# Normalised rows split inside the attention stage, column phases stored apart, and 64-column tiles in the last convolution of a two-layer convolution and attention kernel

## The edit

Preparation: only the first two slabs of x are normalised and split; the other slabs' normalised parts are no longer written to DRAM. x is loaded in halves, and all four group norms' coefficients are still made here. Attention stage: each slab's rows of raw x are loaded into `x_rows`, normalised and rounded to the high part by ScalarE, and VectorE subtracts for the low part; the work ahead for the two spare slabs is gone. The values and the local result are stored with each row's columns in four phases (104 columns with the padding). Depthwise stage: phases are read in runs of 26 neighbouring elements; `o_in` is no longer split into two float16 parts but goes to TensorE as float32 with a float32 `vpool`, so the terms are one float32 and two float16 ones. Last stage: the fusing 1x1 is no longer part of the weights. Both branches give 64 channels; each takes one half of TensorE's columns. The channels' high and low parts lie on the two halves of the partitions of `z`, put there by DMA in eight pieces an image, so a tap takes two products. ScalarE and VectorE split the branches' result, and three products with `wf` fuse it. The 1x1 convolution's products are also cut in 64-column halves. Loops of this stage are unrolled.

The diff, cut to its core; a line of "..." marks what is left out:

```diff
-        y_hi_d = nc.dram_tensor("y_hi_d", (SLABS + 2, P, SLAB), F16, kind="Internal").ap()
-        y_lo_d = nc.dram_tensor("y_lo_d", (SLABS + 2, P, SLAB), F16, kind="Internal").ap()
-        attn_d = nc.dram_tensor("attn_d", (B, C, H, W), F32, kind="Internal").ap()
-        local_d = nc.dram_tensor("local_d", (B, C, H, W), F32, kind="Internal").ap()
+        attn_d = nc.dram_tensor("attn_d", (B, C, H, WQ), F32, kind="Internal").ap()
+        local_d = nc.dram_tensor("local_d", (B, C, H, WQ), F32, kind="Internal").ap()
...
-        vpool = tile(top, "vpool", [H, P], F16)
+        vpool = tile(top, "vpool", [H, P], F32)
...
-        w1_hi = [tile(top, f"w1_hi{i}", [P, TAPS, P], F16) for i in range(2)]
-        w1_lo = [tile(top, f"w1_lo{i}", [P, TAPS, P], F16) for i in range(2)]
+        ws_hi = tile(top, "ws_hi", [P, TAPS, PIX], F16)
+        ws_lo = tile(top, "ws_lo", [P, TAPS, PIX], F16)
+        wf_hi = tile(top, "wf_hi", [P, P], F16)
+        wf_lo = tile(top, "wf_lo", [P, P], F16)
+        eye2 = tile(top, "eye2", [P, PIX], F16)
...
+        slab_hi = [tile(mid, f"slab_hi{i}", [P, WS + 2, WP], F16) for i in range(2)]
+        slab_lo = [tile(mid, f"slab_lo{i}", [P, WS + 2, WP], F16) for i in range(2)]
...
-                    sp.dma_start(xb[b % 3][:], x[b].rearrange("c h w -> c (h w)")).then_inc(s_x[b % 3], 16)
-
-                load_x(0)
-                sp.wait_ge(s_w, LOADED)
-                load_x(1)
-                sp.wait_ge(s_used, 1)
-                load_x(2)
-                for b in range(B):
                     for i in range(2):
-                        sp.wait_ge(s_ylo, 2 * b + i + 1)
-                        rows_ = slice(b * ROWS + i * (ROWS // 2), b * ROWS + (i + 1) * (ROWS // 2))
-                        for part, dst in ((y_hi, y_hi_d), (y_lo, y_lo_d)):
-                            sp.dma_start(dst[rows_].rearrange("s c n -> c s n"),
-                                         ap(part[i], YH * WP, 0, P, 0, [[WS * WP, ROWS // 2], [1, SLAB]])
-                                         ).then_inc(s_stored[i], 16)
-                        if i == 1 and b + 3 < B:
-                            load_x(b + 3)
-                for i in range(2):
-                    sp.wait_ge(s_stored[i], 32 * B)
+                        half = slice(i * (HW // 2), (i + 1) * (HW // 2))
+                        sp.dma_start(xb[b % 3][:, half], x[b].rearrange("c h w -> c (h w)")[:, half]).then_inc(s_x[2 * b + i], 16)
+
+                for b in range(3):
+                    load_x(b)
+                sp.wait_ge(s_ylo, 2)
+                load_x(3)
...
-                def norm(b, i):
-
-                    act.wait_ge(s_coef, b + 1)
-                    rows_ = image(b, i * YR, YR if i == 0 else H - YR)
-                    act.activation(rows_, rows_, ACT.Identity, bias=gn[:, b, 8:9], scale=gn[:, b, 7:8]).then_inc(s_nrm, 1)
-
-                def y_hi_part(b, i):
-                    act.wait_ge(s_nrm, 2 * b + i + 1)
+                def normalise_first():
+
+                    act.wait_ge(s_coef, 1)
+                    rows_ = xb[0][:, 0:FIRST * W]
+                    act.activation(rows_, rows_, ACT.Identity, bias=gn[:, 0, 8:9], scale=gn[:, 0, 7:8]).then_inc(s_nrm, 1)
+                    act.wait_ge(s_nrm, 1)
                     act.wait_ge(s_zero, BORDERS)
-                    if b:
-                        act.wait_ge(s_stored[i], 32 * b)
-                    act.activation(inner(y_hi, i), image(b, i * (H - YR), YR), ACT.Copy).then_inc(s_yhi, 1)
+                    for k in range(2):
+                        act.activation(inner(slab_hi, k), first_rows(k), ACT.Copy).then_inc(s_yhi, 1)
...
-                for i in range(2):
-                    norm(0, i)
-                    y_hi_part(0, i)
-                root(1)
-                for i in range(2):
-                    norm(1, i)
-                y_hi_part(1, 0)
-                root(2)
-                for i in range(2):
-                    norm(2, i)
-                y_hi_part(1, 1)
-                y_hi_part(2, 0)
-                root(3)
-                y_hi_part(2, 1)
-                for i in range(2):
-                    norm(3, i)
-                    y_hi_part(3, i)
...
-                def load(row, i):
-                    for part, src in ((slab_hi, y_hi_d), (slab_lo, y_lo_d)):
-                        sp.dma_start(part[i][:].rearrange("p a b -> p (a b)"),
-                                     src[bass.ds(row, 1)].rearrange("s c n -> (s c) n")).then_inc(s_slab[i], 16)
+                def load(k):
+
+                    if k > 2:
+                        sp.wait_ge(s_slo, k - 2)
+                    (b, j), (r0, r1) = divmod(k, ROWS), slab_rows(k)
+                    sp.dma_start(x_rows[:, r0:r1].rearrange("p a b -> p (a b)"),
+                                 x[b, :, WS * j - 1 + r0:WS * j - 1 + r1].rearrange("c h w -> c (h w)")).then_inc(s_slab, 16)
...
-                            mm = pe.matmul(ps_1[1][PIX * par:PIX * par + PIX, k * PIX:(k + 1) * PIX], o_n[g][:, k, :],
-                                           ident[:, PIX * par:PIX * par + PIX], start=True, stop=True)
+                            out = ps_1[1][PIX * par:PIX * par + PIX, 0:3 * PIX].rearrange(
+                                "p (f r w g) -> p w r g f", f=PH, r=WS, w=3)[:, k]
+                            mm = pe.matmul(out, o_n[g][:, k, :], ident[:, PIX * par:PIX * par + PIX], start=True, stop=True)
...
+                def split_rows(k, w):
+
+                    (b, _), (r0, r1) = divmod(k, ROWS), slab_rows(k)
+                    rows_ = x_rows[:, r0:r1]
+                    if w == 1:
+                        act.wait_ge(s_slab, 16 * (k - 1))
+                        act.activation(rows_, rows_, ACT.Identity, bias=gn[:, b, 8:9], scale=gn[:, b, 7:8]).then_inc(s_snorm, 1)
+                    if w == 2:
+                        act.wait_ge(s_snorm, k - 1)
+
+                        act.wait_ge(s_proj, 7 * (2 * k - 2))
+                        act.activation(inner(slab_hi, k), rows_, ACT.Copy).then_inc(s_shi, 1)
...
+                def split_rows(k):
+
+                    dve.wait_ge(s_shi, k - 1)
+                    r0, r1 = slab_rows(k)
+                    dve.tensor_tensor(inner(slab_lo, k), x_rows[:, r0:r1], inner(slab_hi, k),
+                                      ALU.subtract).then_inc(s_slo, 1)
...
-                    terms = ((vpool, o_hi), (vpool, o_lo), (flip, r_hi), (flip, r_lo))
+                    terms = ((vpool, o_in[j]), (flip, r_hi), (flip, r_lo))
                     for r in range(H // BR):
                         if past(n):
                             pe.wait_ge(c_mlo, CG * n - CG + r + 1)
                         for k, (place, rows_) in enumerate(terms):
                             for ph in range(PH):
                                 out = ps_m[r][ph * Q:(ph + 1) * Q, 0:MN].rearrange("p (k g) -> p k g", g=WG)
-                                src = ap(rows_, CB * WQ, 0, H, ph, [[WQ, CB], [PH, WG]])
-                                mm = pe.matmul(out, place[:, r * Q:(r + 1) * Q], src, start=(k == 0), stop=(k == 3))
+                                src = ap(rows_, CB * WQ, 0, H, ph * WG, [[WQ, CB], [1, WG]])
+                                mm = pe.matmul(out, place[:, r * Q:(r + 1) * Q], src, start=(k == 0), stop=(k == 2))
...
-                    dve.tensor_tensor(sum2[:], o_in[j][:, :, 0:WQ - 2], o_in[j][:, :, 1:WQ - 1], ALU.add).then_inc(c_sum2, 1)
+                    dve.tensor_tensor(groups(sum2, 0, 3, 0, WG), groups(o_in[j], 0, 3, 0, WG), groups(o_in[j], 1, 3, 0, WG),
+                                      ALU.add)
+                    dve.tensor_tensor(groups(sum2, 3, 1, 0, WG - 1), groups(o_in[j], 3, 1, 0, WG - 1),
+                                      groups(o_in[j], 0, 1, 1, WG - 1), ALU.add).then_inc(c_sum2, 1)
...
-                    dve.wait_ge(c_ohi, n + 1)
-                    dve.tensor_tensor(o_lo[:], o_in[j][:], o_hi[:], ALU.subtract).then_inc(c_olo, 1)
                     dve.wait_ge(c_rhi, n + 1)
-                    dve.tensor_tensor(r_lo[:, :, PADL:PADL + W + 1], r_sum[:], r_hi[:, :, PADL:PADL + W + 1],
-                                      ALU.subtract).then_inc(c_rlo, 1)
+                    dve.tensor_tensor(r_lo[:], r_sum[:], r_hi[:], ALU.subtract).then_inc(c_rlo, 1)
...
+                def place(p, k):
+
+                    n = PIECES * p + k
+                    sp.wait_ge(f_zhi, n + 1)
+                    sp.wait_ge(f_zlo, n + 1)
+                    if p == 0 and k == 0:
+                        sp.wait_ge(f_zero, BORDERS)
+                    if p:
+                        sp.wait_ge(f_y, GROUPS * (p - 1) + min(GROUPS, 3 * k + 4))
+                    at = slice(1 + k * ZR, 1 + (k + 1) * ZR)
+                    for src, half, plane, dst in ((zs_hi, 0, 0, 0), (zs_lo, 0, 0, PIX), (zs_hi, PIX, 1, PIX), (zs_lo, PIX, 1, 0)):
```

(194 more changed lines are left out.)

497 lines of the change are left out of this document (258 added, 239 removed).

## What the kernel has to compute

```python
# x: (4, 128, 96, 96) float32; all convolutions have stride 1
x = x + L0(_gn(x)); x = x + L1(_gn(x))          # _gn: group norm, 32 groups of 4 channels

# L0
local = bn(conv1x1(x, w_local2)) + bn(conv3x3(x, w_local1))
q, k, v = windows(conv1x1(x, w_qkv))             # 8x8 windows, 16 heads of 8 channels
attn = softmax(einsum('wnid,wnjd->wnij', q, k) * scale + bias)
out = einsum('wnij,wnjd->wnid', attn, v)         # back to (B, C, H, W)
ax = avgpool(reflect_pad(out, bottom=1), 8, 1)   # over 8 rows
ay = avgpool(reflect_pad(out, right=1), 1, 8)    # over 8 columns
out = ax + ay + local
out = depthwise8x8(reflect_pad(out, 1, 1), w_dw) # one 8x8 filter per channel
out = conv1x1(bn(out), w_pw)

# L1, G = 64
x1, x2 = x[:, :64], x[:, 64:]
kern = w_k * (mean(x1)[:, :, None] * w_kernel + b_kernel) + b_k      # 9 taps per image and channel
y_res = depthwise3x3(x1, kern)
y_stat = conv3x3(x2, w_static) + b_static        # 64 -> 64 channels
out = einsum('nchw,oc->nohw', concat([y_res, y_stat], 1), w_fuse) + b_fuse
```

## Baseline

| | |
|---|---|
| median of 3 runs | 2866.7 us (2864.6 to 2869.44) |
| profiled execution | 2867.72 us, span 2865.9 us |
| TensorE matmul (PE) | 2550.4 us busy, 89% |
| TensorE weight load (PEld) | 1471.8 us, 51% |
| VectorE (DVE) | 2097.7 us, 73% |
| ScalarE (ACT) | 1585.5 us, 55% |
| GpSimd (POOL) | 949.5 us, 33% |
| DMA | 370.38 MB, HBM read 140.88 MB, written 100.59 MB |

### Profiler output for the unedited kernel

The page is one execution under the profiler, slowest core; times in us unless marked ns, Lnnn a source line. Parts: engine busy times, 40 slices in busy tenths (PEclk is TensorE's granted clock), DMA queues, the critical chain, the costliest instruction groups (busy, mean ns, idle before and its releaser), DMA issues. The chain is left out here.

```text
span 2865.9 us, 75327 instructions
## 1 busy us (share of the span) xinstructions
PE 2550.4 (89%) x29719; PEld 1471.8 (51%) x29719; DVE 2097.7 (73%) x3714; ACT 1585.5 (55%) x2916; POOL 949.5 (33%) x890
## 2 busy tenths in 40 slices
PE   1029999999999999999999999959999967999999
PEld 1015555555555555555555555524444433555555
DVE  5747777777777777777777777779999946656541
ACT  3525666666666666666666666635555534434331
POOL 2014444444444444444444444422322321000000
PEclk9999999999999999999999999979999987999999
DMA  7743444444444444444444444476767643343411
GB/s 247 280 161 91 117 114 111 110 110 116 117 123 116 110 110 118 115 112 110 110 114 117 120 122 110 110 167 173 184 174 179 169 141 124 101 144 107 122 44 45
DMA packets 288432, 370.38 MB, mean 129 GB/s; under 512 B 177889, under 2 KB 254625, under 8 KB 287073
## 3 DMA queue, kind: packets, MB, share of 16 engines
q1 hardware_dynamic: 283152, 362.25, 48.2%
q10 hardware_dynamic: 4560, 2.48, 0.4%
q0 software_dynamic: 384, 1.00, 0.1%
HBM read 140.88 MB, written 100.59 MB: 84 GB/s over the span
## 5 line engine op out<-in xcount | busy, mean ns | idle before, releaser
L922 POOL TENSOR_TENSOR p_lo<-p,p_hi 128x512 f16<-128x512 f32 x576 | 678.4, 1178 | 901.3 <-ACT p_hi L869 648.7
L868 ACT ACTIVATE p<-ps 128x512 f32<-128x512 f32 x576 | 344.6, 598 | 137.8 <-PE ps L756 135.1
L989 DVE TENSOR_REDUCE mx<-ps 128x8 f32<-128x512 f32 x582 | 392.4, 689 | 15.4 <-PE ps L725 6.4
L869 ACT ACTIVATE p_hi<-ps 128x512 f16<-128x512 f32 x576 | 341.6, 593 | 0.0
L969 DVE TENSOR_TENSOR v_lo<-ps_p,v_hi 64x192 f16<-64x192 f32 x392 | 146.4, 373 | 206.0 <-ACT v_hi L858 200.3
L668 PE MATMUL ps_l<-slab_hi,wl_hi 128*128 128x384 f16 x882 | 294.0, 333 | 0.0
L1480 PE MATMUL ps_c<-z_hi,w_hi 128*128 128x384 f16 (+1 forms) x864 | 283.2, 328 | 11.6 <-DVE z_lo L1672 11.6
L669 PE MATMUL ps_l<-slab_lo,wl_hi 128*128 128x384 f16 x882 | 292.9, 332 | 0.0
L670 PE MATMUL ps_l<-slab_hi,wl_lo 128*128 128x384 f16 x882 | 292.9, 332 | 0.0
L1482 PE MATMUL ps_c<-z_hi,w_lo 128*128 128x384 f16 (+1 forms) x864 | 282.7, 327 | 0.0
L1481 PE MATMUL ps_c<-z_lo,w_hi 128*128 128x384 f16 (+1 forms) x864 | 282.7, 327 | 0.0
(11 more groups left out here) (182 smaller groups left out, 6113.6 us busy)
## 6 DMA issues: line engine op xcount, KB each, us to landing
qblk<-qblk SPq DMA_DIRECT2D x194, 384.0 KB, 5.2
kz_hi<-k_hi SPq DMA_DIRECT2D x194, 96.0 KB, 2.6
xb<-in_x SPq DMA_DIRECT2D x4, 4608.0 KB, 16.3
local_d<-loc SPq DMA_DIRECT2D x48, 384.0 KB, 5.1
attn_d<-o_t SPq DMA_DIRECT2D x48, 384.0 KB, 5.6
o_in<-attn_d SPq DMA_DIRECT2D x128, 144.0 KB, 4.1
l_in<-local_d SPq DMA_DIRECT2D x128, 144.0 KB, 4.0
taps<-in_bands SPq DMA_DIRECT2D x32, 576.0 KB, 5.4
```

The lines of the kernel that those rows point to most:

```text
L868: act.activation(p32[w % SLOTS][:], ps_2[w % 2][:], ACT.Exp)
L869: act.activation(p_hi[w % SLOTS][:], ps_2[w % 2][:], ACT.Exp).then_inc(s_exp, 1)
L922: pool.tensor_tensor(p_lo[w % SLOTS][:], p32[w % SLOTS][:], p_hi[w % SLOTS][:], ALU.subtract).then_inc(s_plo, 1)
L989: dve.tensor_reduce(mx[:, w * HALF:(w + 1) * HALF], ps_1[w % 2][:].rearrange("p (h j) -> p h j", h=HALF), AX.X, ALU.max).then_inc(s_max, 1)
```

## Measured

The edit saved 5.1% of the run time.

| | before | after |
|---|---|---|
| median | 2867.73 us (2864.6 to 2869.44) | 2722.36 us (2719.86 to 2723.43) |
| ratio, 95% interval | | 0.9493 [0.9477, 0.9509] |
| span of the profiled execution | 2865.9 us | 2721.6 us |
| PE busy | 2550.4 us | 2418.3 us |
| DVE busy | 2097.7 us | 2142.0 us |

A forecast was written before the change was run, and what follows sets the result against it. Four stages run in sequence: TensorE bounds the last and attention stages, VectorE the depthwise stage, DMA of x and slabs the preparation. Gains 85 + 60 + 35 = 180 us give 2687 us, 8 times in 10 between 2620 and 2750 us.

The forecast's parts named there:

- The term of the last stage: Last stage, paced by TensorE alone: 21 slots instead of 27 a group, 94 us in 96 groups, counted as 85 us gained.
- that of the depthwise stage: Depthwise stage: VectorE loses `o_lo`, 1.88 us of a 13.3 us chunk; estimated gain 1.1 us a chunk, 35 us in all.
- that of the preparation: Preparation: without the slabs only 19 MB of x are left; TensorE starts near 115 us instead of 179 us, 60 us gained.
- the attention stage, put at nothing: Attention stage, TensorE's: ends some 10 us earlier without the spare slabs, and the splits beside it take that back.
- The prediction's strongest way to slower: Last stage: branches' tiles run one after another, 42 slots a group, 235 us more, 3007 us; slower given 0.04.
- the new work fits beside TensorE: Last stage: VectorE and ScalarE gain a split each, about 0.6 us a group, which still fits beside.
- VectorE is full and what is taken from it is gained: Depthwise stage: VectorE is full at 13.3 us a chunk; removing `o_lo` was estimated to gain 1.1 us a chunk, 35 us.

## Looking back

### Why the time fell inside the range although two large terms did not come

The prediction said 2687 us in a range of 2620 to 2750 us; the kernel took 2722.36 us, ratio 0.9493 [0.9477, 0.9509]. The direction and the range held. It forecast 180 us of gain and 145 us came: the last stage and the preparation gave most, as forecast. The term of the last stage was 25.4 us too large, that of the depthwise stage 20.5 us and that of the preparation 3.7 us; 13.6 us from the attention stage, put at nothing, made up for a part.

**The main cause, the last stage.** The largest part of the gain is less work on TensorE here: a group of four rows takes 21 slots of 0.163 us instead of 27. The prediction made 94 us of this in 96 groups and entered 85 us. The stretch from the first 3x3 product to the end fell from 466.1 to 406.5 us, 59.6 us. That 64-column tiles of different branches run side by side was right: they start in pairs every 0.16 us, and with the order changed so that all products of one branch come before all of the other, the same products took 135 us more (2857.55 us), and a group 5.14 us instead of 3.42 us where TensorE waited for nothing. The prediction's strongest way to slower, in which the branches' tiles run one after another, did not come true.

**The step that failed there** was that the new work fits beside TensorE. The arithmetic did: VectorE is 132 of 160 us busy from 2340 us on. What the prediction didn't price is the order of one DMA queue. The changed kernel copies each image's normalised rows into `z` in eight pieces, on the queue that also loads a later image's 4.7 MB of x, and twice that load goes out just ahead of pieces that are needed at once. A piece then landed 16.2 us after its issue, ScalarE waited 15.19 us for a buffer ahead of the branches' split, and TensorE stood still for 7.93 and 12.76 us and came back at 1.2 GHz (slots of 0.32 us). With x loaded in eighths behind the pieces the kernel took 2700.09 us, ratio 0.9418 [0.9402, 0.9434], and the stretch 385.6 us: 80.5 us of gain, near the 85 us. The page "DMA: Bandwidth & Descriptors" of the Trainium skill, section "Two DMAs through the same engine are not ordered", says that within one queue of one DMA engine descriptors start in order; the trace agrees, with 16.2 us of landing behind the big load, which itself took 17.0 us, and at most 5.7 us without. The other 13 us of the 94 were not isolated; 8.9 of 27.1 us of the weight loads' waits for the branches' split were left.

**The preparation** was forecast at 60 us and gave 56.3 us, TensorE's first projection at 122.7 us instead of 179.0 us. The size was nearly right, but in part by luck, since the reason given accounts for less than half of it when it is put back alone. The prediction worked it out from the bytes, 24 MB of slabs at 240 to 330 GB/s. Writing 23.6 MB back without the arithmetic cost 24.2 us (2750.22 us in all); making ScalarE's and VectorE's passes over x again without any bytes stored cost 57.5 us (2782.83 us), in a schedule in which VectorE also waited 8.1 us for a load that had not held it up before the change. The passes were thus the larger part, which the prediction left out. The kernel before had both in one ring: ScalarE waited 21.3 us for the slabs' stores and VectorE 20.2 us for ScalarE. How the gain divides between passes and bytes stays open. In the changed kernel VectorE sets the end: 50 of 60 us busy at a DMA share of 0.22, with the weights' splits and the statistics.

**The attention stage** was forecast at no change: 10 us from the spare slabs' work, taken back by the splits. The first part was right, the second wrong. The stage gave 13.6 us, 12.4 of them in the last turns, where the spare slabs' work had been: from the start of the 95th of the 96 units to the last values product it was 42.6 us before and 30.2 us after. A unit takes 17.15 us in both traces, so ScalarE's and VectorE's splits cost nothing, beside a TensorE that is 98.98 of 100 us busy before and after.

**The depthwise stage** was forecast at 1.1 us a chunk of four channels, 35 us, and gave 14.5 us. VectorE's 1.88 us subtraction was gone and TensorE's mixing got quicker as forecast (a float32 quad of tiles takes 0.69 us and a float16 one 0.18 us, where a strided float16 quad took 0.37 us). The step that failed is that VectorE is full and what is taken from it is gained. A chunk came every 12.86 us in the mean instead of 13.31 us, every 12.66 us in the quicker rounds. In those VectorE waits 1.08 us for GpSimd's sums and 0.46 us for ScalarE's `r_hi`; its additions in two pieces and a wider `r_lo` take some of the rest. The round through VectorE's `r_sum` (the average over the columns plus the local branch), ScalarE's `r_hi`, VectorE's `r_lo` and sums and GpSimd's sums sets the pace: with GpSimd's 0.82 us for the fourth column phase left out, a chunk came every 11.89 us and the kernel took 2696.17 us, ratio 0.9407 [0.9392, 0.9423], 26 us less, with no work taken from VectorE or TensorE. The granted clock may play a part. In the changed kernel it fell to 0.94 to 0.97 in this stage, where it had been 1.00, with TensorE waiting 46.4 us in 29 chunks (2.5 us at most) ahead of the mixing, against 31.2 us in 30 before (1.4 us at most); some float32 quads then took 1.39 us. With GpSimd's sums cut it was 1.00 again and the slower rounds were gone. By the difference of 12.86 and 12.66 us they cost some 6 us in the stage, an estimate; the clock was not changed by itself.

### What to carry to other kernels

Before an engine's removed work is counted as gain, write down the whole round through the other engines; what is nearly full may be one station of a chain that is almost as long. Look at every queue in issue order when a change adds small urgent DMAs: a big load that nobody waits for is cut in parts and issued behind them. When two costs lie side by side in a stage, bytes and arithmetic, put each back alone and compare the schedules, since their prices need not add (24 and 57 us here, 56 us together).

### What the runs showed of the hardware that was not expected

- Tiles in different column halves overlap even when they don't stand next to each other in the program. With one branch's 18 products ahead of the other's 18, the second branch started with three of the first still to start, and the loss was 1.7 us a group (5.14 us instead of 3.42 us) where no overlap would have cost 2.93 us. The Trainium skill's page "TensorE: Matmul & The Clock Gate", section "The mechanism", says that matmuls start and end in program order; the trace's starts show it otherwise across column halves (a product of the second branch at 2460.65 us, the last ones of the first at 2460.81, 2460.97 and 2461.14 us), and the time bears the trace out.
- Four 96x32 float16 tiles with 416 columns each took 0.37 us with elements read at a stride of four and 0.18 us with runs of 26 neighbouring elements. The Trainium skill's page "SBUF — State Buffer", section "Door 1: The DMA port swizzle", says that two hits in a 16-byte line suffice for full rate; a stride of 8 bytes has two, and the measured doubling speaks against that here. The tiles' shape, weights and output are the same in both kernels; no run changes the stride alone.
- A float32 quad of such tiles took 0.69 us, nearly four times a float16 one, so one float32 term in place of two strided float16 terms (0.74 us) cost TensorE nothing.
